# Mixture-of-experts tail of an attention layer: token rows that carry every expert's weight, the second bias added ahead of the second matmul, pair numbers read ahead

## Chip, cores and metric

The kernel runs on one core of a Trainium2 chip. The metric is the device time of one execution in microseconds (us); lower is better.

## What is computed

One layer over 2048 tokens of width 128 (32 sequences of 64): a cross attention with a gate, then a feed-forward layer in which each token goes to the one expert of eight that its router scores highest.

```python
x = x + xattn(layernorm(x), ctx, ctx)            # 16 heads, masked, gated, projected
n = layernorm(x)
scores = softmax(n @ Wg + bg)                    # 8 experts
top = argmax(scores)
weight = scores[top]                             # one number per token
h = silu(n @ W1[top] + b1[top])                  # 128 -> 512
x = x + weight * (h @ W2[top] + b2[top])         # 512 -> 128
```

## The kernel before

The tokens are 16 tiles of 128. The first part of the kernel (attention, projection, second layernorm, router) is untouched by the change except for its last few VectorE (DVE) instructions. The change is in the expert part.

**Sorting by expert.** DVE finds each token's best expert (`chosen`, a one-hot of 8 columns, L692) and the softmax weight of it (L695 and L696). From counts per expert it works out a slot for each token, so that tokens stand in order of their expert. SyncE (SP) writes each token's normalised row and its residual row (2 x 128 floats) to a table in HBM, `token_rows`, tile by tile (L266), and at the end two numbers more per token, the weight and the expert's rank (`marks`, L270). GpSimd (POOL) then gathers the rows by 16 indirect DMAs in slot order into `got_rows` (L337), one tile each; it waits for the indices (L753), for the rows and for the marks.

**Pairs.** After sorting a tile holds rows of one or more experts. A pair is (tile, expert); 16 + 8 - 1 = 23 pairs cover all cases. `pair` (L770) holds one number per pair, tile x 8 + expert, with 128 added for surplus pairs that do nothing. Every engine reads a pair's number into a register with `value_load` (a TENSOR_LOAD and two register instructions) and builds addresses from it.

**The loop over 23 pairs**, with TensorE (PE), ScalarE (ACT) and DVE in step by semaphores; `START` = 2 is added to some of them at the beginning so that a wait on a pair before the first one is already met:

- PE, `turn_rows(t)` (L1049): transposes a gathered tile into PSUM. `first_layer(i)` (L1052 to L1058): reads the pair number, waits for the transposed tile, for the pair's first-layer weights and for `silu` of pair i-2, then four 128x128 float32 matmuls into one of two hidden banks. `second_layer(i)` (L1063 to L1067): waits for `silu` of pair i and for the bank's reader, then four matmuls into one of two `y_banks`. The order on PE is turn_rows(i+2), first_layer(i+1), second_layer(i).
- ACT, `silu(i)` (L494 to L500): four activations of 128x128 from the hidden bank with the expert's bias.
- DVE, in the order copy_slotT(i+2), fetch_w1(i+2), finish(i). `copy_slotT(t)` (L786 and L787): copies the transposed tile to SBUF (`slotT`, which shares `gateT`) and spreads the marks into 8 weights per row, `row_weights`. `fetch_w1(i)` (L779 to L781): reads the pair number, waits until pair i-2 has left the buffer, copies the expert's 128x512 weights to `w1_now`. `finish(i)` (L793 to L801): waits for the second layer, adds the expert's bias into `y_bias` (L794), waits for that, and adds `y_bias` times the row's weight for this expert to the residual row in `got_rows` (L801). Rows of other experts have weight 0.
- POOL scatters tile t to the output when pair t + 7 is finished (L342).

One float32 matmul of this loop stands in the trace as two MATMULs with a weight load (LDWEIGHTS, engine PEld) each, so a layer of a pair shows as x8.

## Time and profile before

| | us |
|---|---|
| three runs | 159.68, 159.93, 162.62 (median 159.93) |
| the profiled execution, own time | 159.28 |
| its span, first to last instruction | 157.2 |
| PE busy / weight loads (PEld) / DVE / ACT / POOL in the span | 126.8 / 90.4 / 102.3 / 73.6 / 61.2 |

What lies around the span is 2.1 us. Busy times are sums over the whole span, which has several stages; the pair loop is only its last third. A matmul's end is modelled in the trace, so PE looks busy longer than it is; the weight loads (PEld) show better when PE's stream pauses. "issue" as the end of a wait means that the engine waited for nothing that the profile shows, such as register work or an instruction that its sequencer had not handed over yet.

### The profile page before, as it was taken

To read this page: it belongs to the slowest core of one execution; us is meant where nothing else is said; L and a number is where in the kernel's file an instruction comes from. 1 tells how busy PE (TensorE), PEld (TensorE's weight loads), DVE (VectorE), ACT (ScalarE), POOL (GpSimd) and SP (SyncE) were. 2 spreads that over 40 slices of the span, in tenths; PEclk is the share of its full clock that TensorE was granted. 3 is DMA by queue.
4 is the path that set the end of the run, shared out by engine and by line. 5 is a ranking of instruction groups with operands and counts; after the bars stand their busy time and mean duration, and the time that the engine had idled before them with its cause. 6 is when DMAs were issued, how large, how long until landed. Compare 5 with 4: busy or idle time off the path is not lost.

```text
span 157.2 us, 3902 instructions
## 1 busy us (share of the span) xinstructions
PE 126.8 (81%) x1183; PEld 90.4 (57%) x1185; DVE 102.3 (65%) x291; ACT 73.6 (47%) x202; POOL 61.2 (39%) x78
## 2 busy tenths in 40 slices
PE   6795699999999596998841796888999988888820
PEld 2272466666666235674420333888988888788720
DVE  0478649889988796879539965466666664454320
ACT  3114955755854742258864001455445445445500
POOL 1145753985633300300000077777305433443440
PEclk9999999999999959999998558999999999999995
DMA  4999993000000000003372013333300011011010
GB/s 121 273 348 434 434 402 142 4 0 6 2 4 0 0 4 0 0 4 133 133 269 4 0 48 106 100 103 101 91 1 32 22 35 35 17 38 33 19 33 17
DMA packets 9747, 13.95 MB, mean 89 GB/s; under 512 B 3456, under 2 KB 7680, under 8 KB 9472
## 3 DMA queue, kind: packets, MB, share of 16 engines
q1 hardware_dynamic: 8160, 10.25, 18.3%
q0 software_dynamic: 1280, 3.16, 7.0%
q10 hardware_dynamic: 288, 0.30, 0.7%
q8 instruction: 10, 0.16, 0.4%
q14 instruction: 9, 0.07, 0.2%
HBM read 10.55 MB, written 3.16 MB: 87 GB/s over the span
## 4 chain that ended last, share of the span: by engine, by line
PE 45%; issue 13%; DVE 13%; POOL 11%; ACT 7%; DMA 4%; ACTq 1%; SPq 1%; DVEq 1%; POOLq 0%
PE product_banks L1066 9%; PE bank_y L1057 8%; PE score_banks L1057 8%; DMA x_all<-in_x 4%; ACT hiddenT L499 4%; PE bank_y L825 3%; DVE sim L568 3%; POOL q_sum L291 3%; PE score_banks L961 3%; POOL x_plus_b L306 3%; POOL xn L299 2%; POOL k_sum L285 2%; PE score_banks L955 2%; PE product_banks L903 2%; DVE in_lane L741 2%
## 5 line engine op out<-in xcount | busy, mean ns | idle before, releaser
L337 POOL DMA_INDIRECT got_rows<-token_rows,indices x16 | 16.4, 1025 | 30.0 <-DVE indices L753 25.4
L499 ACT ACTIVATE hiddenT<-bank_y,b_all 128x128 f32<-128x128 f32 x48 | 13.7, 368 | 26.8 <-PE bank_y L1057 26.8
L342 POOL DMA_INDIRECT out<-got_rows,indices x16 | 15.8, 984 | 25.2 <-DVE got_rows L801 25.2
L1066 PE MATMUL product_banks<-w_all,hiddenT 128*128 x184 | 24.4, 276 | 0.7 <-ACT hiddenT L499 0.7
L1066 PEld LDWEIGHTS product_banks<-w_all,hiddenT 128*128 128x128 f32 x184 | 22.4, 192 | 0.9 <-issue 0.9
L568 DVE TENSOR_TENSOR sim<-score_banks,cst 128x1024 f32<-128x1024 f32 x16 | 18.8, 1215 | 0.7 <-PE score_banks L888 0.7
L499 ACT ACTIVATE hiddenT<-score_banks,b_all 128x128 f32<-128x128 f32 x44 | 12.5, 368 | 11.7 <-PE score_banks L1057 11.7
L1057 PE MATMUL bank_y<-gateT,w_now 128*128 x96 | 13.8, 287 | 3.6 <-ACT hiddenT L499 2.1
L378 ACT ACTIVATE q_heads<-q_sum,cst 128x256 f32<-128x256 f32 x32 | 14.4, 504 | 4.8 <-POOL q_sum L291 4.8
L825 PE MATMUL bank_y<-warm 128*128 128x512 bf16 x31 | 13.1, 591 | 4.1 <-DVE slot_parts L729 2.7
L1057 PEld LDWEIGHTS bank_y<-gateT,w_now 128*128 128x128 f32 x96 | 11.6, 191 | 6.5 <-issue 6.2
L781 DVE COPY w_now<-w_all 128x512 f32 x23 | 10.2, 444 | 6.9 <-issue 3.2
L1057 PE MATMUL score_banks<-gateT,w_now 128*128 x88 | 12.7, 287 | 2.4 <-DVE w_now L781 0.8
L801 DVE SCALAR_TENSOR_TENSOR got_rows<-y_bias,row_weights,got_rows 128x128 f32 x23 | 8.1, 352 | 8.0 <-DVE y_bias L794 8.0
L794 DVE TENSOR_TENSOR y_bias<-product_banks,b_all 128x128 f32<-128x128 f32 x23 | 6.7, 291 | 10.0 <-PE product_banks L1066 9.3
L1057 PEld LDWEIGHTS score_banks<-gateT,w_now 128*128 128x128 f32 x88 | 10.6, 191 | 4.1 <-issue 3.9
L285 POOL TENSOR_TENSOR k_sum<-k_parts 128x256 f32<-128x256 f32 x8 | 5.8, 728 | 15.1 <-DVE k_parts L550 15.1
L903 PE MATMUL product_banks<-sim,values 64*32 64x256 f32 x256 | 9.2, 384 | 1.9 <-DVE sim L568 1.9
L580 DVE SCALAR_TENSOR_TENSOR ret_sum<-product_banks,cst,ret_sum 128x256 f32<-128x256 f32 x16 | 7.7, 483 | 4.7 <-ACT ret_sum L397 4.4
L888 PE MATMUL score_banks<-q_heads,k_sum 32*64 32x256 f32 x256 | 9.7, 412 | 1.4 <-ACT q_heads L378 1.4
L860 PE MATMUL bank_x<-ctxT,wat 128*128 128x256 f32 x32 | 8.7, 394 | 2.3 <-ACT xT L371 1.4
L825 PEld LDWEIGHTS bank_y<-warm 128*128 128x128 bf16 x33 | 4.1, 133 | 10.2 <-issue 5.8
(147 smaller groups left out, 214.7 us busy)
## 6 DMA issues: line engine op xcount, KB each, us to landing
w_all<-in_w SPq DMA_DIRECT2D x2, 2048.0 KB, 12.5
token_rows<-rows SPq DMA_DIRECT2D x4, 512.0 KB, 3.3
x_all<-in_x SPq DMA_DIRECT2D x4, 256.0 KB, 6.9
ctxT<-in_ctx SPq DMA_DIRECT2D x4, 256.0 KB, 7.6
cst<-in_consts SPq DMA_DIRECT2D x1, 748.0 KB, 6.4
b_all<-in_b SPq DMA_DIRECT2D x1, 512.0 KB, 17.1
wat<-in_w_attn SPq DMA_DIRECT2D x1, 448.0 KB, 4.9
cst<-in_consts ACTq DMA_DIRECT2D x1, 290.5 KB, 4.0
```

The lines of the kernel that those rows point to most:

```text
L285: pool.tensor_tensor(k_sum[m % 2][:, :], k_parts[:, 0, :], k_parts[:, 1, :], ALU.add).then_inc(k_summed, 1)
L337: pool.indirect_dma_start(out=got_rows[:, t, :], out_offset=None, in_=token_rows[:, :], in_offset=bass.IndirectOffsetOnAxis(ap=indices[:, ...
L342: pool.indirect_dma_start(out=out[:, :], out_offset=bass.IndirectOffsetOnAxis(ap=indices[:, t:t + 1], axis=0), in_=got_rows[:, t, D:2 * D] ...
L378: last = nc.scalar.activation(q_heads[m % 2][:, g, :], q_sum[m % 2][:, :], ACT.Copy, scale=head_mask[:, g:g + 1])
L499: last = nc.scalar.activation(hiddenT[r][:, c, :], h_bank[:, P * c:P * c + P], ACT.Silu, bias=b1_all[:, bass.ds((v & (EXPERTS - 1)) * HC + ...
L568: nc.vector.tensor_tensor(sim[j][:, :, :].rearrange("p r (g i) -> p r g i", i=SEQ), score_banks[:, :, UNIT * j:UNIT * j + UNIT].rearrange( ...
L781: nc.vector.tensor_copy(w1_now[r][:, :], w1_all[:, bass.ds((v & (EXPERTS - 1)) * HIDDEN, HIDDEN)]).then_inc(w1_copied, 1)
L825: mm(bank_y[:, :], warm[:, 0:P], warm[:, :], start=True, stop=True)
L888: last = mm(score_banks[SEQ * b:SEQ * b + SEQ, r, UNIT * j:UNIT * j + UNIT], k_sum[m % 2][rows_of, keys], q_heads[m % 2][rows_of, :, queries],
L903: last = mm(out_of, values[m % 2][keys, j, Q * r:Q * r + Q], sim[j][keys, r, :], start=True, stop=True)
L1057: last = mm(hidden_banks[r][:, P * c:P * c + P], w1_now[r][:, P * c:P * c + P], slotT[:, bass.ds(((v >> 3) & (TILES - 1)) * P, P)], start= ...
L1066: last = mm(y_banks[r][:, 0:D], hiddenT[r][:, c, :], w2_all[:, bass.ds(((v & (EXPERTS - 1)) * HC + c) * D, D)], start=(c == 0), stop=(c == ...
```

## The change

Three parts, all for the pair loop.

1. A row of the table in HBM carries 9 numbers behind its 256 floats instead of 2: the weight for each of the eight experts (zero for all but the chosen one) and a zero for surplus pairs. DVE makes them as `expert_weights` (a MEMSET and a TENSOR_TENSOR) before the counts; SP writes 36 bytes per token. `row_weights`, its MEMSET and the 16 instructions L787 go away.
2. `finish` becomes `add_b2` (residual row += bias x weight, both in SBUF, no need of the second layer) and `add_y` (residual row += second layer's bank x weight, straight from PSUM). `y_bias` goes away. PE's second layer of pair i now waits for `out_done` of pair i-2.
3. The pair number is tile x 16 + expert with expert 8 for surplus pairs, so that the instructions on `surplus` and `pair_f` go away. `load_pair(i)` reads the number and works out the registers once; on DVE it stands between add_b2 and add_y, three pairs ahead, on PE between the first and the second layer, two pairs ahead. ACT's reading stays where it was.

```diff
-ROW = 2 * D + 2
-WEIGHT, RANK = 2 * D, 2 * D + 1
+ROW = 2 * D + EXPERTS + 1
+PACK = 2 * EXPERTS
...
-            sp.wait_ge(weight_done, 1)
+            sp.wait_ge(weight_done, 2)
...
-                sp.dma_start(row_tiles[:, :, WEIGHT:ROW], marks[:, :, :]).then_inc(weights_out, 16)
+                sp.dma_start(row_tiles[:, :, 2 * D:ROW], expert_weights[:, :, :]).then_inc(weights_out, 16)
...
-            nc.vector.reciprocal(marks[:, :, 0], power_sum[:, :]).then_inc(weight_done, 1)
+            chain(nc.vector.reciprocal(top_weight[:, :], power_sum[:, :]))
+            nc.vector.memset(expert_weights[:, :, EXPERTS:EXPERTS + 1], 0.0).then_inc(weight_done, 1)
+            nc.vector.tensor_tensor(expert_weights[:, :, 0:EXPERTS], chosen[:, :, :],
+                                    top_weight[:, :].unsqueeze(2).broadcast_to(te), ALU.mult).then_inc(weight_done, 1)
...
-            step(nc.vector.tensor_scalar(surplus[:, :], pair_expert_f[:, :], float(EXPERTS), float(P), ALU.is_equal, ALU.mult))
...
-            chain(nc.vector.scalar_tensor_tensor(out=pair_f[:, :], in0=pair_expert_f[:, :], scalar=float(last),
-                                                 in1=pair_tile_f[:, :], op0=ALU.min, op1=ALU.add))
-            nc.vector.tensor_tensor(pair[:, :], pair_f[:, :], surplus[:, :], ALU.add).then_inc(pairs_known, 1)
+            dve.wait_ge(dve_step, experted)
+            nc.vector.tensor_tensor(pair[:, :], pair_expert_f[:, :], pair_tile_f[:, :], ALU.add).then_inc(pairs_known, 1)
...
+            def load_pair(i):
+                v = dve.value_load(pair[0:1, bass.ds(i, 1)], min_val=0, max_val=PACK * (TILES - 1) + EXPERTS)
+                experts[i] = dve.snap(v & (EXPERTS - 1))
+                tile = (v >> 4).with_bounds(max_val=TILES - 1)
+                tiles_at[i] = dve.snap(tile * ROW)
+                weights_at[i] = dve.snap(tile * ROW + (v & (PACK - 1)).with_bounds(max_val=EXPERTS))
...
-                nc.vector.tensor_scalar(row_weights[:, EXPERTS * t:EXPERTS * t + EXPERTS], const("expert_rank"),
-                                        got_rows[:, t, RANK:ROW], got_rows[:, t, WEIGHT:RANK], ALU.is_equal, ALU.mult
-                                        ).then_inc(weighted, 1)
-
-            def finish(i, r):
-                v = pair_values.pop(i)
+
+            def add_b2(i):
+                dve.wait_ge(out_done, START + i)
+                row = got_flat[:, bass.ds(tiles_at[i] + D, D)]
+                nc.vector.scalar_tensor_tensor(out=row, in0=b2_all[:, bass.ds(experts[i] * D, D)],
+                                               scalar=got_flat[:, bass.ds(weights_at[i] + 2 * D, 1)], in1=row,
+                                               op0=ALU.mult, op1=ALU.add).then_inc(b2_added, 1)
+
+            def add_y(i, r):
+                dve.wait_ge(b2_added, i + 1)
                 dve.wait_ge(y_done, START + i + 1)
-                nc.vector.tensor_tensor(y_bias[r][:, :], y_banks[r][:, 0:D],
-                                        b2_all[:, bass.ds((v & (EXPERTS - 1)) * D, D)], ALU.add).then_inc(y_biased, 1)
...
-                nc.vector.scalar_tensor_tensor(out=row, in0=y_bias[r][:, :], scalar=row_weights[:, bass.ds(v, 1)], in1=row,
+                row = got_flat[:, bass.ds(tiles_at[i] + D, D)]
+                nc.vector.scalar_tensor_tensor(out=row, in0=y_banks[r][:, 0:D],
+                                               scalar=got_flat[:, bass.ds(weights_at[i] + 2 * D, 1)], in1=row,
                                                op0=ALU.mult, op1=ALU.add).then_inc(out_done, 1)
...
-                finish(i, i % 2)
+                add_b2(i)
+                if i + 3 < PAIRS:
+                    load_pair(i + 3)
+                add_y(i, i % 2)
...
             def second_layer(i, r):
-                v = pair_values.pop(i)
                 pe.wait_ge(silu_done, START + i + 1)
-                pe.wait_ge(y_biased, START + i - 1)
+                pe.wait_ge(out_done, START + i - 1)
...
                     first_layer(i + 1, 1 - i % 2)
+                if i + 2 < PAIRS:
+                    load_pair(i + 2)
                 second_layer(i, i % 2)
```

DVE, one turn of the loop in its middle, before, from the waits of `finish` of one pair to the bias addition of the next (ISA and REGISTER_ALU are register work):

```order
L801 REGISTER_ALU [waits out_done,weighted,y_biased]
L801 REGISTER_ALU
L801 ISA
L801 SCALAR_TENSOR_TENSOR got_rows<-y_bias,row_weights,got_rows 128x128
L786 COPY gateT<-score_banks 128x128 [waits slotT_done]
L787 TENSOR_SCALAR row_weights<-cst,got_rows 128x8
L779 TENSOR_LOAD pair
L779 ISA x2
L781 REGISTER_ALU [waits hidden_done]
L781 ISA
L781 COPY w_now<-w_all 128x512
L794 ISA [waits y_done]
```

The same turn after, from `add_y` of one pair to that of the next:

```order
L804 SCALAR_TENSOR_TENSOR got_rows<-product_banks,got_rows 128x128 [waits y_done,b2_added]
L791 COPY gateT<-score_banks 128x128 [waits slotT_done]
L786 REGISTER_ALU [waits hidden_done]
L786 ISA
L786 COPY w_now<-w_all 128x512
L796 ISA [waits out_done]
L796 ISA
L796 REGISTER_ALU
L796 ISA
L796 SCALAR_TENSOR_TENSOR got_rows<-b_all,got_rows 128x128
L778 TENSOR_LOAD pair
L778 ISA x2
```

The wait for the second layer (`y_done`) has moved from before the bias addition to the last instruction of the turn; the reading of the pair number has moved from before the weight copy to the place between the two additions; four register instructions now stand before the bias addition, and L787 is gone.

PE, before, from a transposition to the second layer's first matmul:

```order
L1049 MATMUL score_banks<-cst,got_rows 128x128 [waits slotT_copied,got5]
L1052 TENSOR_LOAD pair
L1052 ISA x2
L1057 REGISTER_ALU [waits silu_done,w1_copied,slotT_copied]
L1057 REGISTER_ALU
L1057 ISA
L1057 MATMUL bank_y<-gateT,w_now 128x128 x4
L1066 REGISTER_ALU [waits y_biased,silu_done]
L1066 ISA
L1066 MATMUL product_banks<-w_all,hiddenT 128x128
```

The same place after:

```order
L1055 MATMUL score_banks<-cst,got_rows 128x128 [waits slotT_copied,got5]
L1069 ISA [waits silu_done,w1_copied,slotT_copied]
L1069 MATMUL bank_y<-gateT,w_now 128x128 x4
L1060 TENSOR_LOAD pair
L1060 ISA x2
L1077 REGISTER_ALU [waits out_done,silu_done]
L1077 ISA
L1077 MATMUL product_banks<-w_all,hiddenT 128x128
```

The reading of the pair number has moved behind the first layer's matmuls, and one register instruction instead of three stands between the first layer's waits and its first matmul.

## Rows read from the trace of the kernel before

**Rows 1.** Busy time by engine in one stretch: the pair loop (width, then PE, PEld, DVE, ACT, POOL)
```profile
96.27:150.46 54.19, 48.21 (x383) 43.86 (x383) 29.54 (x95) 26.22 (x92) 26.43 (x27) 1.00 0.18 51
```
**Rows 2.** Groups by line of PE's weight loads, same stretch (busy, mean ns | idle before)
```profile
L1066 PEld LDWEIGHTS product_banks<-w_all,hiddenT 128*128 128x128 f32 x184 | 22.4, 192 | 0.9 <-issue 0.9
L1057 PEld LDWEIGHTS bank_y<-gateT,w_now 128*128 128x128 f32 x96 | 11.6, 191 | 6.5 <-issue 6.2
L1057 PEld LDWEIGHTS score_banks<-gateT,w_now 128*128 128x128 f32 x88 | 10.6, 191 | 4.1 <-issue 3.9
```
**Rows 3.** Timeline, 102.8 to 110.0 us (start, length, engine, line; idle before)
```profile
102.82 0.97 PEld L1057 LDWEIGHTS score_banks<-gateT,w_now 128*128 128x128 f32 x8
103.03 0.29 DVE L794 TENSOR_TENSOR y_bias<-product_banks,b_all 128x128 f32<-128x128 f32 x1 [0.65 <-PE product_banks L1066]
103.67 0.35 DVE L801 SCALAR_TENSOR_TENSOR got_rows<-y_bias,row_weights,got_rows 128x128 f32 x1 [0.35 <-DVE y_bias L794]
103.71 0.97 PEld L1066 LDWEIGHTS product_banks<-w_all,hiddenT 128*128 128x128 f32 x8
103.94 0.28 DVE L786 COPY gateT<-score_banks 128x128 f32<-128x128 f32 x1
...
104.14 0.28 DVE L787 TENSOR_SCALAR row_weights<-cst,got_rows 128x8 f32<-128x8 f32 x1
...
104.58 0.43 DVE L781 COPY w_now<-w_all 128x512 f32 x1 [0.17 <-issue]
...
105.41 0.97 PEld L1057 LDWEIGHTS bank_y<-gateT,w_now 128*128 128x128 f32 x8 [0.66 <-issue]
...
107.19 0.14 PEld L1049 LDWEIGHTS score_banks<-cst,got_rows 128*128 128x128 f32 x1
...
107.38 0.97 PEld L1057 LDWEIGHTS score_banks<-gateT,w_now 128*128 128x128 f32 x8
...
110.00 0.97 PEld L1057 LDWEIGHTS bank_y<-gateT,w_now 128*128 128x128 f32 x8 [0.69 <-issue]
```
**Rows 4.** Timeline, late in the loop, when no tile is transposed any more
```profile
130.95 0.97 PEld L1057 LDWEIGHTS score_banks<-gateT,w_now 128*128 128x128 f32 x8 [0.71 <-issue]
...
134.61 0.43 DVE L781 COPY w_now<-w_all 128x512 f32 x1 [0.48 <-issue]
...
135.44 0.97 PEld L1057 LDWEIGHTS score_banks<-gateT,w_now 128*128 128x128 f32 x8 [0.70 <-issue]
```
**Rows 5.** Register work of three lines (ns min/median/max; DVEq, PEldq are the sequencers)
```profile
L779 DVEq TENSOR_LOAD <-pair x23: 300/305/554, 93.1 to 144.9; - x23
L779 DVEq FUSED_REGOPS  x23: 190/190/216, 93.7 to 145.2; - x23
...
L1057 PEldq ALU_OP  x46: 36/36/47, 95.9 to 146.3; - x46
```
**Rows 6.** Chain that ended last, at the loop's end (start, length, what)
```profile
146.56 1.17 PE bank_y L1057 x8
...
149.29 1.17 PE product_banks L1066 x8
...
151.85 0.98 POOL out L342
```
**Rows 7.** Chain, ahead of the loop
```profile
90.44 4.90 PE bank_y L825 x11
95.34 0.23 PE score_banks L1049
```
**Rows 8.** What the tile `marks` and the gathers took (ns min/median/max, first and last start)
```profile
L692 DVE TENSOR_TENSOR chosen<-rank_of_top,marks x1: 292/292/292, 83.1 to 83.1; 128x128 bf16<-128x128 f32 x1
...
L270 SPq DMA_DIRECT2D token_rows<-marks x1: 359/359/359, 84.0 to 84.0; - x1
...
DMA to landing us min/median/max: 3.9/3.9/3.9
...
L337 POOL DMA_INDIRECT got_rows<-token_rows,indices x16: 994/998/1219, 90.8 to 110.8; - x16
```

More of the change, by code:

```diff
@@ L128, in build @@
         power_sum = sb("power_sum", [P, TILES])
-        marks = sb("marks", [P, TILES, 2])
+        best_rank = sb("best_rank", [P, TILES])
+        top_weight = sb("top_weight", [P, TILES])
+        expert_weights = sb("expert_weights", [P, TILES, EXPERTS + 1])
         rank_of_top = sb("rank_of_top", te)
@@ L152, in build @@
         pair_expert_f = sb("pair_expert_f", [P, PAIRS])
-        surplus = sb("surplus", [P, PAIRS])
-        pair_f = sb("pair_f", [P, PAIRS])
         pair = sb("pair", [P, PAIRS], I32)
-        row_weights = sb("row_weights", [P, 2 * P])
         is_tile = sb("is_tile", [P, TILES, TILES], F16)
@@ L168, in build @@
         hiddenT = [sb(f"hiddenT{r}", [P, HC, P]) for r in range(2)]
-        y_bias = [sb(f"y_bias{r}", [P, D]) for r in range(2)]
         score_banks = stack.enter_context(nc.psum_tensor("score_banks", [P, GROUPS, 512], F32))
@@ L222, in build @@
         slotT_done, slotT_copied, w1_copied = map(sem, ("slotT_done", "slotT_copied", "w1_copied"))
[L223 to L224 removed]
+        hidden_done, silu_done, y_done, b2_added, out_done = map(
+            sem, ("hidden_done", "silu_done", "y_done", "b2_added", "out_done"))
         START = 2
[L229 removed]
+        ring_counts = [slotT_copied, hidden_done, silu_done, y_done, out_done]
         block = stack.enter_context(nc.Block())
@@ L267, in _ @@
                              ).then_inc(rows_out, 16)
-            sp.wait_ge(weight_done, 1)
-            with nc.allow_non_contiguous_dma(reason="one weight and one rank per token"):
-                sp.dma_start(row_tiles[:, :, WEIGHT:ROW], marks[:, :, :]).then_inc(weights_out, 16)
+            sp.wait_ge(weight_done, 2)
+            with nc.allow_non_contiguous_dma(reason="a few weights per token"):
+                sp.dma_start(row_tiles[:, :, 2 * D:ROW], expert_weights[:, :, :]).then_inc(weights_out, 16)
         @block.gpsimd
@@ L340, in _ @@
             for t in range(TILES):
-                pool.wait_ge(out_done, t + EXPERTS)
+                pool.wait_ge(out_done, START + t + EXPERTS)
                 pool.indirect_dma_start(out=out[:, :],
@@ L493, in silu @@
             def silu(i, r):
-                v = act.value_load(pair[0:1, bass.ds(i, 1)], min_val=0, max_val=2 * P - 1)
+                v = act.value_load(pair[0:1, bass.ds(i, 1)], min_val=0, max_val=PACK * (TILES - 1) + EXPERTS)
                 act.wait_ge(hidden_done, START + i + 1)
@@ L808, in _ @@
                 copy_slotT(t)
+            load_pair(2)
             for i in range(PAIRS):
@@ L1049, in turn_rows, with load_pair @@
                 nc.tensor.transpose(slot_banks[t % 2][:, 0:P], got_rows[:, t, 0:D], ident).then_inc(slotT_done, 1)
+            experts, tiles_at = {}, {}
+            def load_pair(i):
+                v = pe.value_load(pair[0:1, bass.ds(i, 1)], min_val=0, max_val=PACK * (TILES - 1) + EXPERTS)
+                experts[i] = pe.snap(v & (EXPERTS - 1))
+                tiles_at[i] = pe.snap((v >> 4).with_bounds(max_val=TILES - 1) * P)
             def first_layer(i, r):
-                pair_values[i] = v = pe.value_load(pair[0:1, bass.ds(i, 1)], min_val=0, max_val=2 * P - 1)
                 pe.wait_ge(slotT_copied, START + min(i, TILES - 1) + 1)
@@ L1057, in first_layer @@
                     last = mm(hidden_banks[r][:, P * c:P * c + P], w1_now[r][:, P * c:P * c + P],
-                              slotT[:, bass.ds(((v >> 3) & (TILES - 1)) * P, P)], start=True, stop=True)
+                              slotT[:, bass.ds(tiles_at[i], P)], start=True, stop=True)
                 last.then_inc(hidden_done, 1)
             def second_layer(i, r):
-                v = pair_values.pop(i)
                 pe.wait_ge(silu_done, START + i + 1)
-                pe.wait_ge(y_biased, START + i - 1)
+                pe.wait_ge(out_done, START + i - 1)
                 for c in range(HC):
-                    last = mm(y_banks[r][:, 0:D], hiddenT[r][:, c, :], w2_all[:, bass.ds(((v & (EXPERTS - 1)) * HC + c) * D, D)],
+                    last = mm(y_banks[r][:, 0:D], hiddenT[r][:, c, :], w2_all[:, bass.ds(experts[i] * (HC * D) + c * D, D)],
                               start=(c == 0), stop=(c == HC - 1))
                 last.then_inc(y_done, 1)
+            for i in range(2):
+                load_pair(i)
             turn_rows(0)
```

24 lines of the change are left out of this document (7 added, 17 removed).

## Prediction

> **What bounds the kernel now.** I read four views, in this order. First the busy time by engine in the pair loop, from the first matmul of pair 0 to the end of the last one [rows 1]. It lasts 54.19 us, a third of the span, and PE's weight loads fill 43.86 us of it, so PE's stream stands still for 10.33 us. DVE is busy for 29.54 and ACT for 26.22 us, so no other engine is full by its busy time. Second, the groups of PE's weight loads: almost all of the pause stands in front of first layers, 0.9 us in front of a second layer, the last one [rows 2]. "issue" as its end says that the trace names no semaphore for it, so the cause has to be read from the timeline.
>
> Third, the timeline of two pairs [rows 3]. A layer's weight loads follow each other without a pause from 102.82 to the next layer at 103.71: 0.89 us per layer. A transposition takes 0.19 (107.19 to 107.38). PE needs 0.89 + 0.89 + 0.19 = 1.97 us per pair, 3.94 for two; but from 105.41 to 110.00 two pairs take 4.59, with one pause of 0.66 to 0.69 at the first of them. What makes it? The first layer that starts at 105.41 needs its weights in `w1_now`, copied at 104.58 to 105.01. On DVE this copy stands behind the whole `finish` of the pair whose second layer ended before 103.03: bias addition 0.29, a gap of 0.35 (the second instruction waits for the first, then does its register work), addition to the row 0.35, tile copy and row weights (pitch 0.27 and 0.20), a gap of 0.17, copy 0.43, and then 0.40 until PE starts. From 103.03 to 105.41 that is 2.38 us. PE has work for 1.72 us in that time (the rest of one first layer, a second layer, a transposition; it runs dry 0.66 before 105.41). The next first layer (107.38) then comes straight behind its transposition, because the pause has given DVE time. So it is a latency round DVE, not DVE's busy time, that costs one pause per two pairs. Late in the loop, without transpositions, the same shows: 130.95 to 135.44, 4.49 us for two pairs, with pauses of 0.71 and 0.70 [rows 4], where PE alone would need 4 x 0.89 = 3.56.
>
> Fourth, the register work [rows 5]: reading a pair number takes DVE's sequencer 0.305 + 0.19 us, plus small instructions. Where other instructions are queued behind `finish` this is nearly hidden (0.17 idle before the copy at 104.58); late in the loop, with nothing queued, the copy waits 0.48 [rows 3, 4].
>
> **The change part by part.** *The round over DVE.* The bias addition leaves it (0.29), with the gap behind it (0.35) and the row weights (0.20). The additions' order puts only `add_y` between the second layer's end and the next copy: 0.35, tile copy pitch 0.27 (it overlaps the addition's end), then the weight copy 0.20 later, 0.43 long. On PE two of three register instructions between wait and matmul go, 0.036 each, in the trace about 0.1 apart: 0.40 becomes 0.2. Sum 0.27 + 0.20 + 0.43 + 0.2 = 1.10, and up to 0.15 more if the copy's two register instructions aren't hidden; against 2.38. As PE has 1.72 us of work meanwhile, more than 0.4 us of reserve remains, and the pause goes. Without transpositions PE's work shrinks by up to two times 0.19, but the tile copy leaves the round too (0.27).
>
> *What is then late next.* On PE nothing but its own work, 1.97 us in the 14 turns with a transposition and 1.78 in the 9 without. Beside it stands the round over ACT: the last first layer starts at 146.56 and its second layer at 149.29, 2.73 us later [rows 6]; with three layers of 0.89 between, PE arrives after 2.67. So in the late turns ACT's round sets (2.73 + 0.89) / 2 = 1.81 per pair. With a transposition PE takes 2.86 and ACT is in time.
>
> *DVE's own turn.* After `add_y` come tile copy and weight copy; the bias addition's register work waits for `add_y`, because both write one row and carry a semaphore between them. From `add_y`'s start: 0.35, semaphore 0.1, four register instructions (between 0.036 and 0.19 each with gaps [rows 5]; I take 0.55 in all), then pair number 0.305 + 0.19 with small ones 0.65, wait and start 0.1: 1.75 us. The bias addition (0.35) runs beside the pair number, the two copies beside the register work: together 0.35 + 0.20 + 0.43 + 0.35 is 1.33 and done earlier. 1.75 is under 1.97, but hardly under 1.81. This is the term I know least: from 1.33 (all register work hidden) to 2.8 (none hidden, rival 1). I take 1.75, because DVE's trace shows register work nearly hidden behind two queued instructions [rows 3], and here it stands behind three.
>
> A rule of the Trainium skill speaks against this: the page "DMA: Bandwidth & Descriptors", section "Latency and other measured facts", gives a floor of about 600 ns for a tensor_load. The trace has 300 to 305 ns for 22 of 23 and 554 for the first, which shows no such floor here. By the page's figure DVE's turn would be an estimated 2.05 us, and the loop 9 x 0.24 + 14 x 0.08, about 3.3 us, longer than I say.
>
> *The sum for the loop.* Of 10.33 us of pause, 0.9 before the last second layer stays (nothing is left to fill it). About 1.9 belong to the first turns: 9.4 in front of first layers, less 10.5 double turns at 0.7 to 0.72. There the chain transposition, tile copy, first layer stays and only register work goes; I leave 1.0. For the late turns I add 9 x 0.03 for ACT and as much again for PE's own register work, 0.6. Left are 2.5; the loop gains 7.8 us, between 5.5 (DVE or PE's sequencer hold PE by 0.1 us in each of 23 turns) and 9.0.
>
> *The end.* From the last second layer's start (149.29, 1.17 long) to the last scatter at 151.85 there is 1.39 us [rows 6]. The bias addition and the gap go: 0.29 + 0.35 = 0.64, less up to 0.06, since the remaining addition reads the bank: gain 0.6. The scatter and what follows stay.
>
> *Ahead of the loop.* MEMSET and TENSOR_TENSOR stand before the counts, on the way to the gathers: the nearest row is 0.29 for such a 128x128 operation [rows 8], with the MEMSET at most 0.45 and, where they overlap, 0.2; I take 0.3. They shift the counts, the indices and PE's warm-up matmuls that begin with them. The instructions saved on `pair` and the MEMSET of `row_weights` gain nothing: the first transposition starts when the warm-up queue ends, 90.44 + 4.90 = 95.34 [rows 7]. Reading two pair numbers ahead of it hides behind that queue. PE's shorter register work before its first matmul gives back 0.2. Net loss 0.1.
>
> *The marks' DMA.* It goes from 8 to 36 bytes per token, again 2048 pieces. Issued at 84.0 it lands 3.9 us later, at 87.9; the first gather starts at 90.8 [rows 8], so 2.9 us are free. A gathered row grows by 2.7% (258 to 265 floats); the gathers finish far ahead of their tiles (the last starts at 110.8). Both cost nothing.
>
> Sum: -7.8 - 0.6 + 0.1 = -8.3 us. The profiled execution took 159.28, so 151.0. It lay 0.65 under the median of the runs shown, 159.93; half of that added gives 151.3.
>
> **Rivals.**
>
> 1. *DVE's register work becomes the pace: slower.* If the sequencer can't run ahead of queued instructions, a turn is the sum: 0.35 + 0.1 + 0.55 + 0.35 + 0.65 + 0.27 + 0.43 + 0.1 = 2.8 us. The loop now runs at 54.19 / 23 = 2.36, so from 2.36 on this decides, and at 2.8 it loses 22 x 0.44 = 9.7 us, less 0.5 at the two ends: 159.3 + 9.2 + 0.3 is 169. For it: more register work per turn than before, and a wait for `add_y` in the middle of it. Against it: 0.17 idle where 0.6 of register work stands.
>
> 2. *DVE or PE's sequencer holds partly: faster, but less.* At 2.05 us per turn instead of an average of 1.9, 22 x 0.15 = 3.3 less gain: 154.6. For it: new register instructions that the trace doesn't show, with more results each.
>
> 3. *The pause has another cause*, so the change doesn't do what it says: if only the late turns' 0.48 and PE's 0.2 were saved, 11 x 0.2 + 4 x 0.3 + 0.6 gives 4.0 us: 155.6. Against it: the round of 2.38 explains the two-pair period by itself.
>
> 4. *The marks land late: no change.* If landing went with bytes, 4.5 x 3.9 = 17.6 us from 84.4, that is at 102, 11 us after the gathers' start now; 162. Against it: the time of such small pieces hardly lies in their bytes.
>
> **How the numbers follow.** The forecast's case, 149.6 to 153.3, has 0.72; rivals 2 and 3 together 0.14, all but a sliver faster by over 2%, which is under 156.7 (2% is about what a measurement of this kernel can tell from no change); rival 4 and small gains 0.07; rival 1 and what else makes it slower 0.07. So faster 0.85, same 0.08, slower 0.07. The range reaches from 149.6 (pauses of only 1.6 left) through rival 2 to rival 3, 155.6.
>
> **What would show it.** Right: PE's weight loads in the loop with pauses of 2 to 4 us in sum instead of 10.33, first layers 1.97 us apart in the first 14 turns and about 1.8 to 1.9 in the last; the loop some 46 to 47 us long; the last scatter 0.75 us after the last second layer; DVE's `add_y` waiting for PE in most turns. Wrong: `add_y` that starts late after the second layer because register work stands before it, first layers that still wait for `w1_now`, or a first gather that starts after 91.5.

## The result, and the profile after

| | before | after |
|---|---|---|
| median (us) | 160.46 (159.68 to 162.62, 4 runs) | 148.94 (148.89 to 152.0, 4 runs) |
| the profiled execution, own time | 159.28 | 149.0 |
| its span | 157.2 | 147.2 |

The ratio of after to before is 0.930, interval 0.923 to 0.936. Forecast were 151.3 us and a range of 149.6 to 155.6: faster, as said, but 0.66 us below the range. On some executions of nearly every version, the kernel before among them, the chip was at a lower clock and some per cent slower: the times told below are of the others, and only the pair loop, where the granted clock was 1.00 in every trace, is told of both.

The pair loop, from the first first-layer matmul to the end of the last second layer, in the view of busy time (columns: start and end, length, then busy time and instructions of PE, PEld, DVE, ACT and POOL, the granted clock in units of full speed, the DMA share and GB/s):

```profile
96.20:141.13 44.93, 43.83 (x383) 43.19 (x383) 26.05 (x81) 26.22 (x92) 27.91 (x27) 1.00 0.22 62
```

Against [rows 1] the loop is 9.26 us shorter. PE's weight loads fill 43.19 of its 44.93 us: 1.74 us of pauses are left out of 10.33. The groups of weight loads, whose last column is the idle time before them, name these pauses; with [rows 2] beside them, nearly all idle time in front of first layers (L1069, formerly L1057) has gone:

```profile
L1077 PEld LDWEIGHTS product_banks<-w_all,hiddenT 128*128 128x128 f32 x184 | 22.3, 191 | 0.9 <-issue 0.9
L1069 PEld LDWEIGHTS bank_y<-gateT,w_now 128*128 128x128 f32 x96 | 11.7, 192 | 1.1 <-issue 1.1
L1069 PEld LDWEIGHTS score_banks<-gateT,w_now 128*128 128x128 f32 x88 | 10.7, 192 | 0.6 <-issue 0.6
```

The 1.1 is the wait in front of pair 0's first layer, ahead of the window above; inside it are 0.63 before pair 1's and 0.86 before the last second layer. The timeline of one turn in the middle (start, duration, engine; a bracket gives the idle time before the row) answers to [rows 3]:

```profile
103.69 0.14 PEld L1055 LDWEIGHTS score_banks<-cst,got_rows 128*128 128x128 f32 x1
...
103.80 0.97 PEld L1069 LDWEIGHTS bank_y<-gateT,w_now 128*128 128x128 f32 x8
...
104.07 0.35 DVE L804 SCALAR_TENSOR_TENSOR got_rows<-product_banks,got_rows 128x128 f32 x1 [0.69 <-PE product_banks L1077]
104.34 0.28 DVE L791 COPY gateT<-score_banks 128x128 f32<-128x128 f32 x1
...
104.54 0.42 DVE L786 COPY w_now<-w_all 128x512 f32 x1
104.69 0.97 PEld L1077 LDWEIGHTS product_banks<-w_all,hiddenT 128*128 128x128 f32 x8
...
104.91 0.35 DVE L796 SCALAR_TENSOR_TENSOR got_rows<-b_all,got_rows  x1
...
105.59 0.14 PEld L1055 LDWEIGHTS score_banks<-cst,got_rows 128*128 128x128 f32 x1
...
105.70 0.97 PEld L1069 LDWEIGHTS score_banks<-gateT,w_now 128*128 128x128 f32 x8
```

PE's stream has no bracket at all here: 103.80 to 105.70 is 1.90 us for a pair, 0.89 + 0.90 + 0.11. The first layer at 105.70 has its weights since 104.96 (104.54 + 0.42); before, the copy ended 0.40 us ahead of the first layer and that one had been waited for. DVE's last instruction of a turn now waits for PE in every turn, as the forecast asked:

```profile
L804 DVE SCALAR_TENSOR_TENSOR got_rows<-product_banks,got_rows x23: 349/351/354, 100.3 to 141.2; 128x128 f32 x23
its engine sat idle before it (us, times) until:
  PE product_banks L1077: 15.0, 23
```

Late in the loop two pairs take 3.62 us, from 133.61 to 137.23 (4.49 in [rows 4]), and from a first layer to the second layer of the same pair pass 2.73 us (133.61 to 136.34); the rows of these layers and of the end:

```profile
133.61 0.97 PEld L1069 LDWEIGHTS bank_y<-gateT,w_now 128*128 128x128 f32 x8
...
135.40 0.97 PEld L1069 LDWEIGHTS score_banks<-gateT,w_now 128*128 128x128 f32 x8
...
136.34 0.97 PEld L1077 LDWEIGHTS product_banks<-w_all,hiddenT 128*128 128x128 f32 x8
...
137.23 0.97 PEld L1069 LDWEIGHTS bank_y<-gateT,w_now 128*128 128x128 f32 x8
...
139.96 0.97 PEld L1077 LDWEIGHTS product_banks<-w_all,hiddenT 128*128 128x128 f32 x8 [0.86 <-issue]
...
141.22 0.35 DVE L804 SCALAR_TENSOR_TENSOR got_rows<-product_banks,got_rows 128x128 f32 x1 [0.65 <-PE product_banks L1077]
141.85 0.98 POOL L340 DMA_INDIRECT out<-got_rows,indices  x1 [0.85 <-DVE got_rows L804]
```

From the end of the last second layer (141.13) to the last scatter 0.72 us are left of the 1.39 of [rows 6].

### The profile page after: what moved, and what is told of

It is laid out like the page before. It is cut to its first block, busy times and chain, and to the rows that moved or that the text cites. A ratio compares the mean times of both kernels' runs of the same rounds, so it can differ in the third digit from the quotient of the medians.

```text
span 147.2 us, 3839 instructions
## 1 busy us (share of the span) xinstructions
PE 122.3 (83%) x1183; PEld 89.7 (61%) x1185; DVE 97.9 (67%) x274; ACT 73.6 (50%) x202; POOL 62.2 (42%) x78
## 4 chain that ended last, share of the span: by engine, by line
PE 50%; DVE 13%; POOL 12%; issue 11%; DMA 4%; ACT 4%; SPq 1%; ACTq 0%; DVEq 0%; POOLq 0%
PE product_banks L1077 14%; PE bank_y L1069 7%; PE score_banks L1069 7%; DMA x_all<-in_x 4%; PE bank_y L833 3%; DVE sim L566 3%; POOL q_sum L289 3%; PE score_banks L969 3%; POOL x_plus_b L304 3%; POOL xn L297 3%; POOL k_sum L283 2%; PE score_banks L963 2%; PE product_banks L911 2%; DVE in_lane L742 2%; PE bank_x L868 1%
## 5 line engine op out<-in xcount | busy, mean ns | idle before, releaser
L340 POOL DMA_INDIRECT out<-got_rows,indices x16 | 16.8, 1047 | 14.1 <-DVE got_rows L804 14.1
L804 DVE SCALAR_TENSOR_TENSOR got_rows<-product_banks,got_rows 128x128 f32 x23 | 8.1, 351 | 15.0 <-PE product_banks L1077 15.0
L1069 PE MATMUL bank_y<-gateT,w_now 128*128 x96 | 12.8, 276 | 0.5 <-DVE gateT L791 0.5
L1069 PEld LDWEIGHTS bank_y<-gateT,w_now 128*128 128x128 f32 x96 | 11.7, 192 | 1.1 <-issue 1.1
L1069 PE MATMUL score_banks<-gateT,w_now 128*128 x88 | 11.7, 276 | 0.4 <-DVE gateT L791 0.4
L1069 PEld LDWEIGHTS score_banks<-gateT,w_now 128*128 128x128 f32 x88 | 10.7, 192 | 0.6 <-issue 0.6
L310 POOL TENSOR_TENSOR ret_gate<-retT,gateT 128x512 f32<-128x512 f32 x4 | 5.1, 1274 | 12.5 <-DVE retT L578 12.5
```

The source lines that it names most:

```text
L340: pool.indirect_dma_start(out=out[:, :], out_offset=bass.IndirectOffsetOnAxis(ap=indices[:, t:t + 1], axis=0), in_=got_rows[:, t, D:2 * D] ...
L1069: last = mm(hidden_banks[r][:, P * c:P * c + P], w1_now[r][:, P * c:P * c + P], slotT[:, bass.ds(tiles_at[i], P)], start=True, stop=True)
```

## Experiments

P1 is the weights in the rows, P2 the split of `finish` into `add_b2` and `add_y`, P3 the reading of pair numbers ahead. The first theory: before, one round paced PE, that over DVE (second layer, additions, copies, first layer). When the first runs didn't fit, a second one was formed: there are *two* rounds of nearly equal length, over DVE and over ACT with PE's sequencer, and both had to go. The kernel before took 159.0 to 161.0 us on the four chips of these runs.

Times are given from the fastest run to the slowest, and the bracket behind a ratio to before is its 95% interval. Runs of one version lie up to 2.3 us apart, so a loss is told between fastest runs, from the 148.89 above. Beside it stands the length of the pair loop in the version's trace, which repeats better: 44.93, 44.93 and 44.92 us in three traces of the changed kernel.

**One part undone, one by one.** The first undoes P1:

```diff
-ROW = 2 * D + EXPERTS + 1
+ROW = 2 * D + 2
...
+                nc.vector.tensor_scalar(row_weights[:, t, 0:EXPERTS], const("expert_rank"),
+                                        got_rows[:, t, 2 * D + 1:ROW], got_rows[:, t, 2 * D:2 * D + 1], ALU.is_equal, ALU.mult
```

> The changed kernel with its first part undone: two marks per row again, L787's 16 instructions back behind each tile copy. Theory (a round over DVE with a reserve): from the start of add_y to the next first layer the changed kernel needs 1.1 us and PE has 1.7 us of work, 0.6 in reserve; the row weights cost 0.20 of that, no pause comes, the loop stays at 44.9 us and the time at 148.7 to 149.4. Rival (the parts add up, each gives its own third of the 10 us): 152 or more, with pauses of 3 us more in front of first layers.

Measured 148.82 to 149.0 us, ratio to before 0.936 (0.934 to 0.937), as expected: undoing P1 costs nothing that can be seen in the time, and 0.35 us in the loop of its trace (45.28). The second undoes P2, the third P3 on both engines:

```diff
-                add_b2(i)
...
+                nc.vector.tensor_tensor(y_bias[r][:, :], y_banks[r][:, 0:D],
+                                        b2_all[:, bass.ds(experts[i] * D, D)], ALU.add).then_inc(y_biased, 1)
```

> The changed kernel with its second part undone: y_bias as before, then the addition to the row. Theory of the round: 0.64 comes back into it, 1.76 against 1.73 of PE work, so pauses of 0 to 0.1 per two turns, and 0.6 at the end: 149.6 to 151. Rival (parts add up; this one removes 0.64 us in each of 23 turns, or a third of the gain): 152 or more.

Measured 152.93 to 155.17, with a loop of 48.66: 4.0 us lost, more than the theory of one round allowed, and in the rival's range. The round over DVE is back, 1.96 us from the bias addition at 108.34 to the next first layer at 110.30, and with it a pause of 0.35 (0.19 to 0.40 in the other double turns with a transposition):

```profile
108.34 0.29 DVE L800 TENSOR_TENSOR y_bias<-product_banks,b_all 128x128 f32<-128x128 f32 x1 [0.81 <-PE product_banks L1078]
...
109.02 0.35 DVE L805 SCALAR_TENSOR_TENSOR got_rows<-y_bias,got_rows 128x128 f32 x1 [0.39 <-DVE y_bias L800]
...
109.63 0.43 DVE L788 COPY w_now<-w_all 128x512 f32 x1
...
110.30 0.86 PEld L1070 LDWEIGHTS score_banks<-gateT,w_now 128*128 128x128 f32 x7 [0.35 <-issue]
```

The third run's edit:

```diff
-                if i + 3 < PAIRS:
-                    load_pair(i + 3)
...
-                if i + 2 < PAIRS:
-                    load_pair(i + 2)
...
             def fetch_w1(i, r):
+                load_pair(i)
...
             def first_layer(i, r):
+                load_pair(i)
```

> The changed kernel with its third part undone: pair numbers read where they were read before, on DVE before the weight copy and on PE before the first layer. Theory of the round: the weight copy starts 0.3 later, 1.4 against 1.73, no pause from DVE; PE's register work before each first layer lets it start some 0.08 late, 1.2 us in sum: 149.5 to 150.8. Rival (the place of the reading is what counts): most of the gain is lost, 156 or more.

Measured 153.6 to 155.38, with a loop of 49.91: 4.7 us lost, more than the split, though DVE's round is short here, and neither what the theory said nor the rival's 156. Its timeline shows what paces PE instead, once per two pairs:

```profile
108.62 0.97 PEld L1067 LDWEIGHTS bank_y<-gateT,w_now 128*128 128x128 f32 x8 [0.29 <-issue]
...
109.81 0.43 DVE L787 COPY w_now<-w_all 128x512 f32 x1 [0.69 <-PE bank_y L1067]
109.98 1.14 ACT L497 ACTIVATE hiddenT<-bank_y,b_all 128x128 f32<-128x128 f32 x4 [1.07 <-PE bank_y L1067]
...
111.48 0.97 PEld L1075 LDWEIGHTS product_banks<-w_all,hiddenT 128*128 128x128 f32 x8
...
111.66 0.43 DVE L787 COPY w_now<-w_all 128x512 f32 x1 [0.33 <-issue]
...
112.93 0.74 PEld L1067 LDWEIGHTS bank_y<-gateT,w_now 128*128 128x128 f32 x6 [0.41 <-issue]
```

From 108.62 to 112.93 is 4.31 us: 1.36 until ACT starts, 1.14 of `silu` (to 111.12), and 1.81 until the first layer at 112.93, whose weights were there at 112.09. What fills the 1.81 stands in the trace's records of PE's sequencer (start us, ns):

```
111.156   32 ALU_OP L1075
111.249   46 FUSED_REGOPS L1075
111.373   46 FUSED_REGOPS L1075
111.651   46 FUSED_REGOPS L1075
111.775   46 FUSED_REGOPS L1075
111.899   51 EVENT_SEMAPHORE L1051
112.025  305 TENSOR_LOAD L1057 <-pair
112.389  151 FUSED_REGOPS L1057
112.598   18 SEQ_ASSERT L1057
112.674   51 EVENT_SEMAPHORE L1065
112.780   98 FUSED_REGOPS L1067
```

The sequencer stands at the wait for `silu` (until 111.12), although the matrix unit still has matmuls queued. Only then does it hand over the second layer's four matmuls, one every 0.12 to 0.28 us, read the pair number (0.31 + 0.15 with gaps) and start the first layer, by which time the queue has run dry. That is the second round.

**One part alone.** P1 alone has the edits of the second and third run together, P2 alone those of the first and third, P3 alone those of the first and second.

> The changed kernel with its second and third part undone, so that the first stands alone. Theory of the round: 1.1 + 0.64 + 0.3 is 2.05 against 1.73, a pause of 0.3 per two turns, 3.4 us in the loop, 0.6 at the end and up to 1 of PE's register work: 152.5 to 154. Rival (parts add up): 156 to 157.

> The changed kernel with its first and third part undone, so that the split of the bias addition stands alone. Theory of two rounds: the round over DVE has lost its 0.64, the one over ACT and PE's sequencer keeps the reading before the first layer, 4.2 to 4.3 us per two pairs, as where the third part alone was undone; the row weights lie in reserve: 153.3 to 155.4. Rival (a single round, over DVE): 149.5 to 151.

> The changed kernel with its first and second part undone, so that the reading ahead stands alone. Theory of two rounds: the one over PE's sequencer is short now, the one over DVE has the bias addition and the row weights, 0.2 more than where the second part alone was undone: 4.4 us per two pairs, 154 to 156. Rival (a single round, over PE's sequencer): 149 to 151.

| parts in the kernel | us | ratio to before | pair loop, us |
|---|---|---|---|
| none (before) | 159.0 to 161.0 | 1 | 54.19 |
| P1 | 157.3 to 159.6 | 0.992 (0.988 to 0.996) | 53.05 |
| P2 | 153.5 to 153.9 | 0.960 (0.951 to 0.969) | 50.27 |
| P3 | 153.7 to 154.0 | 0.962 (0.953 to 0.971) | 49.55 |
| P2 and P3 | 148.8 to 149.0 | 0.936 (0.934 to 0.937) | 45.28 |
| all, first chip | 148.9 to 149.0 | 0.930 (0.923 to 0.936) | 44.93 |
| all, two more chips | 148.6 to 150.4 | 0.947 (0.936 to 0.958) and 0.934 (0.928 to 0.941) | 44.93 and 44.92 |

In the loop, P2 gains 3.9 us alone, P3 4.6, and both together 8.9: they nearly add. P2 alone leaves the round over ACT and PE's sequencer (4.19 and 4.31 us per two pairs in its middle, as where P3 was undone), P3 alone leaves the one over DVE (4.19 to 4.62). P1's gain doesn't add: 1.1 us of loop alone, 0.35 beside P2 and P3, since it shortens a round that P2 has already brought into reserve. P1 alone came out slower than both its theory and its rival, and P3 alone 0.3 us under its range. No run undoes the new form of the pair number, with registers worked out once; it is in every row below the first, so a part of P1's 1.1 may be its own, and what it is worth alone is not shown.

**Which engine's reading?** P3 was undone on PE alone and on DVE alone.

```diff
-                if i + 2 < PAIRS:
-                    load_pair(i + 2)
                 second_layer(i, i % 2)
```

> The changed kernel with only PE's reading of the pair number put back before the first layer; DVE's stays ahead. Revised theory (two rounds of about equal length, one over DVE, one over ACT and PE's sequencer: silu ends, the second layer's instructions are handed over, 0.6 us, then the reading and its register work, 1.15, then the first layer, then silu, 2.5; 4.3 us for two pairs): this alone gives what undoing the whole third part gave, about 153.6. Rival (the reading on DVE lengthened the round there): 149.0 to 149.6.

Measured 153.56 and 155.22 (0.982, 0.976 to 0.988), with a loop of 50.12: as slow as with both undone. With P1 and P2 in place, undoing PE's reading costs P3's whole gain.

```diff
-                if i + 3 < PAIRS:
-                    load_pair(i + 3)
                 add_y(i, i % 2)
```

> The changed kernel with only DVE's reading put back before the weight copy; PE's stays ahead. Revised theory: the copy starts some 0.4 later, the round over DVE becomes 1.5 against 1.7 of PE work, no pause: 148.9 to 149.6. Rival (the reading on DVE lengthened the round there): 153 or more.

Measured 150.61, 150.88 and 152.65 (0.951, 0.944 to 0.958): 1.7 us lost where nothing was to be, yet less than the rival said. The times alone wouldn't settle it, as this ratio overlaps with one of the changed kernel's; but the loop is 47.01 us long, 2.1 more than the 44.93 that repeats. Its timeline has 0.32 us of idle time before the weight copies, and the bias addition ends at the turn's end instead of in its middle, 0.18 before the next `add_y`:

```profile
119.19 0.43 DVE L787 COPY w_now<-w_all 128x512 f32 x1 [0.32 <-issue]
119.69 0.35 DVE L797 SCALAR_TENSOR_TENSOR got_rows<-b_all,got_rows  x1
120.22 0.35 DVE L805 SCALAR_TENSOR_TENSOR got_rows<-product_banks,got_rows 128x128 f32 x1 [0.18 <-PE product_banks L1074]
```

In this trace `add_y` waits for PE in 16 of 23 turns, not in all 23, so in the other seven DVE's own turn is late. That these seven make up the whole loss is argued, not shown.

And with nothing but PE's reading moved ahead: P1, P2 and DVE's reading are undone, while the new form of the pair number stays, so it is not quite the kernel before:

> Before, with nothing but PE's reading of the pair number moved behind the first layer, two pairs ahead; row weights, the two-step addition with y_bias and DVE's reading ahead of the weight copy stay as before. Theory of two rounds: the round over ACT and PE's sequencer goes, but the one over DVE, 4.5 to 4.6 us per two pairs, stays as it was: 157 to 159 us, two pairs in the middle still 4.4 us or more apart, and first layers that start right behind the weight copy. Rival (PE's reading alone was the bound, and DVE's round only fitted itself to it): like the reading ahead alone, 153 to 154.5 us, with 4.2 to 4.3 us per two pairs.

Measured 157.14 to 159.3, ratio 0.990 (0.983 to 0.998), with a loop of 53.18: no more than a little, so before it was DVE's round that was the outer one, and PE's stood some tenths of a us inside it. Two pairs in the middle take 4.48 us (105.87 to 110.35), and the first layer starts 0.23 us behind its weight copy (107.70 + 0.43):

```profile
105.87 0.97 PEld L1070 LDWEIGHTS bank_y<-gateT,w_now 128*128 128x128 f32 x8
...
107.70 0.43 DVE L787 COPY w_now<-w_all 128x512 f32 x1 [0.17 <-issue]
...
108.36 0.97 PEld L1070 LDWEIGHTS score_banks<-gateT,w_now 128*128 128x128 f32 x8 [0.56 <-issue]
...
110.35 0.74 PEld L1070 LDWEIGHTS bank_y<-gateT,w_now 128*128 128x128 f32 x6
```

The trace of the kernel before holds PE's reserve itself, in its sequencer's records (start us, ns) of the wait between the reading and the first layer. The wait takes 52 ns where it is already met:

```
104.208  310 TENSOR_LOAD L1052 <-pair
104.865  189 EVENT_SEMAPHORE L1055
...
106.975   52 EVENT_SEMAPHORE L1055
...
109.375  239 EVENT_SEMAPHORE L1055
```

So PE's sequencer was ready only 0.14 and 0.19 us ahead of the weights. P3 alone differs from this run in DVE's reading only, which it moves ahead too, and its loop is 3.6 us shorter (49.55). Where DVE's round is the outer one, it is DVE's reading that counts; PE's counts when that round is gone.

**How far is DVE's register work from the pace (rival 1)?** One more reading of a pair number per turn, whose result nothing uses:

```diff
                 if i + 3 < PAIRS:
                     load_pair(i + 3)
+                    load_pair(i + 3)
                 add_y(i, i % 2)
```

> The changed kernel with one reading more per pair on DVE (the same number read twice between add_b2 and add_y; the result is not used twice). DVE's turn is 1.55 us by the trace (add_y at 105.97, ready for the next at 107.5); 0.56 more makes 2.11 against PE's 1.90 and 1.81: the loop 0.21 x 14 + 0.30 x 8, some 5 us longer, 154. If a reading cost the 600 ns that the page on DMA gives, the turn would be 2.4 and the time 160. If DVE's register work were hidden behind queued work at no cost: 149.

Measured 155.12 to 155.61, nearest to the 154 of the sum: 6.2 us lost, and 6.5 of the loop (51.47). In 14 of 23 turns `add_y` doesn't wait for PE any more; the profile names the bias addition, which ended 1.0 us earlier, so it is the sequencer's work that it waits for:

```profile
119.80 0.35 DVE L804 SCALAR_TENSOR_TENSOR got_rows<-product_banks,got_rows 128x128 f32 x1 [1.00 <-DVE got_rows L796]
120.07 0.28 DVE L791 COPY gateT<-score_banks 128x128 f32<-128x128 f32 x1
120.27 0.42 DVE L786 COPY w_now<-w_all 128x512 f32 x1
120.65 0.35 DVE L796 SCALAR_TENSOR_TENSOR got_rows<-b_all,got_rows  x1
122.00 0.35 DVE L804 SCALAR_TENSOR_TENSOR got_rows<-product_banks,got_rows 128x128 f32 x1 [0.99 <-DVE got_rows L796]
```

The trace's records of DVE's sequencer in this turn (start us, ns): the two readings start 0.626 apart.

```
120.651  351 SCALAR_TENSOR_TENSOR L796
120.674  310 TENSOR_LOAD L778 <-pair
121.019  190 FUSED_REGOPS L778
121.243   23 SEQ_ASSERT L778
121.300  304 TENSOR_LOAD L778 <-pair
121.639  183 FUSED_REGOPS L778
121.856   23 SEQ_ASSERT L778
121.929   21 EVENT_SEMAPHORE L802
121.997  352 SCALAR_TENSOR_TENSOR L804
```

A turn is 2.20 us here, so DVE's own turn in the changed kernel is 2.20 - 0.63 = 1.57. The changed kernel's own records agree: the sequencer's last register instruction of a turn ends 1.45 us after the start of `add_y` (104.073 to 105.523), and from there to the next `add_y` the run above takes 0.12 (121.879 to 121.997). DVE's turn has 0.33 us in reserve to PE's 1.90 and 0.24 to the late 1.81. Rival 1's mechanism is real: DVE's register work sets the pace as soon as one reading more is added.

**Is more to be had?** Three buffers for `w1_now` and `hiddenT`, three hidden banks, and PE two first layers ahead:

```diff
-        w1_now = [sb(f"w1_now{r}", [P, HIDDEN]) for r in range(2)]
+        w1_now = [sb(f"w1_now{r}", [P, HIDDEN]) for r in range(3)]
...
-                if i + 1 < PAIRS:
-                    first_layer(i + 1, 1 - i % 2)
...
+                    first_layer(i + 2, (i + 2) % 3)
```

> The changed kernel with three instead of two buffers for the first layer's weights, its bank and the hidden rows, so that the first layer runs two pairs ahead of the second, and the second tile is transposed before the first layer of pair 0. The round over ACT gets a layer more of room: the pause before pair 1 (0.63) and that before the last second layer (0.86 to some 0.1) go, the late turns fall from 1.81 to 1.78: 147.0 to 147.8. Rival (something else holds these places, such as the gathers' landing): 148.5 to 149.5.

The same with 10 warm-up matmuls instead of 12, beside the changed kernel again on one chip:

> The kernel with three buffers, and 10 instead of 12 warm-up matmuls ahead of the loop. The first transposition waits for the end of these, 0.43 us each; the first gather has landed some 0.8 earlier: the loop starts 0.7 to 0.85 earlier, 147.0 to 147.3 where the kernel with three buffers has 147.8. If the gather or the first weight copy holds the start: 147.8.

> The changed kernel as it is, for comparison on the same chip: 148.8 to 149.1.

And with PE's three readings ahead of the loop handed out between the transpositions, again beside the changed kernel:

```diff
-            for i in range(3):
-                load_pair(i)
+            load_pair(0)
             turn_rows(0)
             turn_rows(1)
+            load_pair(1)
             first_layer(0, 0)
             turn_rows(2)
+            load_pair(2)
             first_layer(1, 1)
```

> The three-buffer version with 10 warm-up matmuls, and PE's three readings ahead of the loop handed out: one before the first transposition, one behind the second, one behind the third. Theory (the first transposition was held by PE's sequencer reading three pair numbers): the first transposition starts 0.5 to 1 us earlier, loop as long as in the other three-buffer version, POOL's scatters at their own pace of 1.28 at the end: 147.0 to 147.6 us. Rival (the row copies on DVE or the warm-up matmuls hold the first turns): 147.8 to 148.0 us, no gain over the three-buffer version without this order.

> The changed kernel once more on the same chip as the three-buffer version, to compare the two: 148.6 to 149.0 us.

Measured 147.79 and 149.69, then 147.85 to 149.17 and 148.3 to 150.14 us, against 148.57 and 150.17, then 148.57 to 150.44, of the changed kernel beside the last two; on the last chip both have the same ratio to before, 0.934 (0.929 to 0.940 and 0.928 to 0.941). The first just reaches its forecast; the other two don't, and 10 warm-up matmuls give the rival's 147.8. So no version is shown to beat the changed kernel in time. In the loop the third buffer did what was said of it: the three traces show 43.48, 43.52 and 43.38 us instead of 44.93, and no pause.

The last order did start the first transposition earlier than the version before it (94.18 instead of 95.03), but the second came only 1.28 us later, and pair 0's first layer at 96.40 instead of 95.87. The profile names the gathers as what both transpositions wait for:

```profile
94.18 0.18 PEld L1059 LDWEIGHTS score_banks<-cst,got_rows 128*128 128x128 f32 x1 [0.38 <-DMA got_rows<-token_rows,indices]
95.46 0.18 PEld L1059 LDWEIGHTS score_banks<-cst,got_rows 128*128 128x128 f32 x1 [1.10 <-DMA got_rows<-token_rows,indices]
```

So neither theory held: behind the readings PE meets neither the warm-up nor the copies next, but the gathered rows. And the pause at the end, 0.86 us before the last second layer, does go, but DVE's turn takes its place. The end of that kernel:

```profile
136.78 3.01 PE L1081 MATMUL product_banks<-w_all,hiddenT 128*128 x24
...
139.16 0.35 DVE L805 SCALAR_TENSOR_TENSOR got_rows<-product_banks,got_rows 128x128 f32 x1
139.85 0.98 POOL L341 DMA_INDIRECT out<-got_rows,indices  x1 [0.30 <-DVE got_rows L805]
139.99 0.35 DVE L797 SCALAR_TENSOR_TENSOR got_rows<-b_all,got_rows  x1 [0.48 <-DVE got_rows L805]
140.38 0.35 DVE L805 SCALAR_TENSOR_TENSOR got_rows<-product_banks,got_rows 128x128 f32 x1
141.14 0.98 POOL L341 DMA_INDIRECT out<-got_rows,indices  x1 [0.31 <-issue]
```

The last three second layers follow each other without a pause and end at 139.79. But `add_y` comes 1.22 us after the one before it, with the bias addition between them, so the last starts 0.59 us after its second layer (0.09 in the changed kernel). POOL's scatters, 1.28 apart, add 0.13 to that. From the end of the last second layer to the last scatter are 1.35 us, 0.72 in the changed kernel.

## Why the prediction was right, and where it was wrong

Right was the direction, with the mechanism as far as it went: the round over DVE was the outer one before (moving PE's reading alone left two pairs at 4.48 us), PE's pauses are 1.74 us now instead of 10.33, `add_y` waits for PE in 23 of 23 turns. By its steps:

- **The sum for the loop, -7.8: the step that failed is "Left are 2.5", with PE's pace beside it.** Measured -9.26. Of the pauses left, 0.9 at the end came as 0.86, 1.0 in the first turns as 0.63, and the 0.6 for late turns as 0.25 (1.74 - 0.63 - 0.86): the loop holds 1.74. That is 0.76 of the miss. The other 0.7 is PE's own work, which I took from before as 43.86 and which is 43.19. A transposition costs PE 0.11 (105.59 to 105.70), not 0.19, when the first layer behind it has nothing to wait for, so that the turn is 1.90 instead of 1.97. I had taken the busy time of a stream with pauses for that of one without; that transpositions make up the whole 0.7 is not shown.
- **The range's lower end.** It changed only the pauses (1.6 left) and held PE's work and the two ends fixed. By the sum itself 1.6 gives 159.28 - 8.7 - 0.6 + 0.1 + 0.3, or 150.4, and the largest gain named for the loop, 9.0, gives 150.1: the 149.6 does not follow from either. The pauses came to 1.74, inside it; what broke it were PE's own work and the small terms, all on one side.
- **The end, -0.6.** Measured -0.67.
- **Ahead of the loop, +0.1.** The first first layer starts at 96.20 instead of 96.27, so -0.07; another trace of the changed kernel has 95.74, so this term is known no better than to half a us. `expert_weights` takes 0.27 and its MEMSET 0.07 beside it.
- **Around the span and the median.** The time around the span fell from 2.08 to 1.8 (unexplained), and the 0.3 that was added towards the median had no counterpart: after's median is its profiled execution to 0.06. Together with the points above: 1.46 + 0.07 + 0.17 + 0.28 + 0.3 is 2.3 us, which is 151.3 - 149.0.
- **The round over DVE, 1.10 with more than 0.4 of reserve.** In the trace above the copy ends at 104.96, 0.74 us before the first layer that needs it. Right; but the prediction had only this round, and missed the one over ACT and PE's sequencer, which alone would have left two pairs at 4.2 to 4.3 us (P2 alone gains 3.9 of 9.3 in the loop). "On PE nothing but its own work" held because the change also moves PE's reading ahead. The prediction priced PE's register work at 0.2 us per first layer; undoing that reading costs 4.7 us. That this second round went too was luck, as far as the prediction goes.
- **Late turns at 1.81.** Right, with the mechanism: 3.62 for two, and 2.73 us from a first layer to its second layer (133.61 to 136.34), as the round over ACT was reckoned.
- **DVE's turn, 1.75, the term least known.** 1.57, on the good side, and a little over half of the 2.8 of rival 1; yet the reserve is one third of a us.
- **Rival 2** (DVE or PE's sequencer holds partly, 154.6) and **rival 3** (155.6) name places that exist: undoing PE's reading gives rival 2's mechanism and 153.6.
- **Rival 4, the marks' DMA.** It lands 4.9 us after its issue instead of 3.9, at 89.2; the first gather starts at 90.97. So a reserve of 1.8 us is left of the 2.9, and the gathers of the larger rows take 998 ns each in the median, as before [rows 8].

```profile
L696 DVE TENSOR_TENSOR expert_weights<-chosen,top_weight x1: 271/271/271, 84.0 to 84.0; 128x128 f32<-128x128 bf16 x1
L695 DVE MEMSET expert_weights<- x1: 72/72/72, 84.0 to 84.0; 128x16 f32 x1
L268 SPq DMA_DIRECT2D token_rows<-expert_weights x1: 360/360/360, 84.3 to 84.3; - x1
...
DMA to landing us min/median/max: 4.9/4.9/4.9
```

- **What would show it.** `add_y` and the last scatter (0.72 us after the last second layer) came as said. Pauses of 1.74 instead of 2 to 4, first layers 1.90 apart instead of 1.97 and a loop of 44.93 instead of 46 to 47 miss on the side of the first point.
- **The rule that was weighed**, the floor of about 600 ns for a tensor_load in the Trainium skill's page "DMA: Bandwidth & Descriptors", section "Latency and other measured facts", isn't seen after either: 302 ns in the median of 23. A whole reading with its register work and gaps, though, is 0.63 us of the sequencer.

```profile
L778 DVEq TENSOR_LOAD <-pair x23: 299/302/555, 92.9 to 134.9; - x23
L778 DVEq FUSED_REGOPS  x23: 190/190/216, 93.5 to 135.2; - x23
```

## What to carry to other kernels

Where a pause comes once per two turns, look for every round that is nearly as long, not only for the one that ends last: shortening that one gains only as far as the next. How long an engine's sequencer stands at its wait (0.14 us here before the change) shows how near the next round is. Count as part of a round what a sequencer does behind a semaphore wait, such as handing over matmuls with computed addresses or reading a register: the matrix unit's queue drains meanwhile. Here moving such a reading ahead of the wait was worth as much (4.7 us) as splitting an addition out of the round (4.0). For the time to come, price the loop by the pace of the stream without its pauses, let the range's low end hold all terms at their favourable ends, not one of them, and see that it follows from the sum.

## What the runs showed of the hardware that was not expected

- A reading of a register from SBUF on DVE takes 0.63 us of its sequencer (0.30 load, 0.19 register work, 0.02 check, the rest gaps). One more reading per turn lengthened the loop by 6.5 us over 20 turns.
- PE's sequencer, once the wait for `silu` was met, handed over the second layer's matmuls, whose addresses are computed, one every 0.12 to 0.28 us. With these, the reading and its register work, 1.81 us passed between the end of `silu` and the next first layer.
- POOL's indirect scatters of 128 rows took 0.98 us and followed each other at 1.28 us where they stood in a queue, 0.30 us apart.
- The write of 2048 pieces of 36 bytes landed in 4.9 us, of 8 bytes in 3.9: 4.5 times the bytes, 1.26 times the time.
